# Scoring both heads of a pair on 64 queries at a time, with per-block masks and a reordered batch loop

### Which function is being tuned?

```python
band = (j > i) | (i - j > WINDOW)                   # i: query, j: key, WINDOW = 128
bias = where(band, NEG_INF, 0.0)
h = layer_norm(x, ln1_w, ln1_b)
q, k, v = (h @ Wq + bq), (h @ Wk + bk), (h @ Wv + bv)      # 16 heads of 16
scores = einsum('blhd,bmhd->bhlm', q, k) / sqrt(16) + bias
attn = softmax(scores)
ctx = einsum('bhlm,bmhd->blhd', attn, v)
x = x + ctx @ Wo + bo
x = x + gelu(layer_norm(x, ln2_w, ln2_b) @ W1 + b1) @ W2 + b2
```

### What was edited?

Queries are cut in 8 pieces of 64 (`HALF`), and `q_pad` holds, per pair, the 64 queries of the one head and the same 64 of the other side by side, piece after piece. One scoring matmul then takes 128 rows (64 queries x 2 heads) against the 192 keys that they can see. There are as many matmuls as before, 8 per pair. The fold takes 128 columns per bank and the maximum 256. `row_max` comes out with all maxima of half the heads in 32 columns, so one transpose per half replaces four, `max_out` copies 64 partitions of 128, and each copy of the maxima to `q_pad` moves 32 pieces of 512 bytes in place of 8 of 2 KB. Memory of `q_h` and `q_l` is written in the new order by the same instructions.

GpSimd's masks come block by block, two selects of 256 elements behind each of the exponentials kc 0 to 2: 6 selects per pair in place of 2, each block with its own wait. The last block's mask on VectorE is two predicated copies of 128. `context` waits in its first half only for the blocks kc 0 and 1, in its second for the rest.

Moves: on TensorE the q projection goes ahead of `context_to_rows` and the values projection behind it; head 0's scores and a quarter of a down projection go ahead of `project_out`; two quarters in place of one go ahead of `n2_transposes`. On ScalarE and VectorE the second half's q and k parts go ahead of the context's banks. On VectorE `outputs(d, 1)` goes ahead of head 3's maximum.

```diff
@@ masks (GpSimd)
-                    until(pool, exp_done, b, NT * (p + 1))
...
-                    for part, n, sign in ((same, 6, 1), (after, 6, -1)):
...
-                            base=0 if sign == 1 else WINDOW - P, pattern=[[0, n], [sign, P]],
...
+                    for kc in range(NT - 1):
+                        until(pool, exp_done, b, NT * p + kc + 1)
...
+                        for s, sign in ((0, 1), (1, -1)):
+                            done = nc.gpsimd.affine_select(
+                                out=block[:, s], in_=block[:, s], compare_op=ALU.is_ge, fill=0.0,
+                                base=0 if sign == 1 else WINDOW - P,
+                                pattern=[[sign * HALF, 2], [0, 2], [sign, HALF]], channel_multiplier=-sign)
+                        done.then_inc(probs_ready, 1)
@@ iteration (ScalarE)
                     values(b, 0)
+                    q_hi(b, 1)
                     values(b, 1)
+                    k_hi(b, 1)
                 if c is not None:
                     round_banks(c, cT_ready, mix_bank, cn_h, cTh_done)
-                if b is not None:
-                    q_hi(b, 1)
-                    k_hi(b, 1)
@@ head_max (VectorE)
-                    nc.vector.copy_predicated(keys[:, :, 0:P - 1],
-                                              wraps[:, 0:P - 1].unsqueeze(1).broadcast_to([P, 2, P - 1]),
-                                              keys[:, :, P + 1:2 * P]).then_inc(merged, 1)
+                    nc.vector.copy_predicated(keys[:, :, 0:HALF],
+                                              wraps_half[:, :].unsqueeze(1).broadcast_to([P, 2, HALF]),
+                                              keys[:, :, P:P + HALF]).then_inc(merged, 1)
...
-                    last = nc.vector.tensor_reduce(row_max[:, 2 * u:2 * u + 2, h], keys[:, :, 0:P + 1], AX_X, ALU.max)
+                    last = nc.vector.tensor_reduce(row_max[:, p, i:i + 2], keys[:, :, 0:P], AX_X, ALU.max)
@@ iteration (VectorE)
-                if c is not None:
-                    rest_of_banks(c, mix_bank, cn_h, cTh_done, cn_l, cTl_done)
                 if b is not None:
                     q_lo(b, 1)
                     k_lo(b, 1)
+                if c is not None:
+                    rest_of_banks(c, mix_bank, cn_h, cTh_done, cn_l, cTl_done)
...
+                    if d is not None:
+                        outputs(d, 1)
                     for h in range(LOW_AT, NH):
                         head_max(b, h)
-                        if h == LOW_AT and d is not None:
-                            outputs(d, 1)
@@ scores (TensorE)
-                for t in range(NT):
...
-                    last = mm(bank[:, c0 + lo:c0 + 2 * P], q_pad[0:MAX_ROW, p, h % 2, P * t:P * t + P],
-                              k_stack[0:MAX_ROW, p, P * (t - 1) + lo:P * (t + 1)], start=True, stop=True)
+                for i in range(4 * (h % 2), 4 * (h % 2) + 4):
...
+                    last = mm(bank[:, c0 + lo:c0 + P + HALF], q_pad[0:MAX_ROW, p, P * i:P * i + P],
+                              k_stack[0:MAX_ROW, p, HALF * (i - 2) + lo:HALF * (i + 1)], start=True, stop=True)
@@ context (TensorE)
+                until(pe, probs_ready, b, 3 * (2 * g + 1) + 2 + half)
+                if half == 1:
+                    until(pe, last_ready, b, 2 * g + 2)
                 if half == 0:
-                    until(pe, probs_ready, b, 2 * g + 2)
-                    until(pe, last_ready, b, 2 * g + 2)
@@ iteration (TensorE)
-                    project_v(b, 1)
+                    project_qk(b, 1, 0)
                     context_to_rows(c)
-                    project_qk(b, 1, 0)
+                    project_v(b, 1)
+                    project_qk(b, 1, 1)
                     context_transposes(c, b)
-                    project_qk(b, 1, 1)
+                    scores(b, 0, c)
+                    down(d, 2, 0, b)
                     project_out(c, 0)
                     project_out(c, 1)
-                    scores(b, 0, c)
-                    for part in range(4):
+                    for part in range(1, 4):
                         down(d, 2, part, b)
                     scores(b, 1, c)
                     scores(b, 2, c)
                     down(d, 3, 0)
+                    down(d, 3, 1)
                     n2_transposes(c)
-                    for part in range(1, 4):
+                    for part in range(2, 4):
                         down(d, 3, part)
```

More of the change, by code:

```diff
@@ L49 @@
 LOW_AT = 3
-NO_KEYS = (0, 1)
+HALF = P // 2
+NTH = L // HALF
 SLOTS = 4
@@ L74, in shape_constants @@
     parts["wraps"] = (k < q).astype(np.float32)
+    parts["wraps_half"] = (np.arange(HALF)[None, :] <= r[:, None] % HALF).astype(np.float32)
     parts["parity"] = np.stack([(r // HD) % 2 == 0, (r // HD) % 2 == 1], 1)
@@ L116, in build @@
         wraps = sb("wraps", [P, P], U32)
+        wraps_half = sb("wraps_half", [P, HALF], U32)
         columns = sb("columns", [P, 10])
@@ L150, in build @@
         ctxT = sb("ctxT", [P, 4, L])
-        maxT = ctxT[0:16, 0:2, :]
+        maxT = ctxT[:, 0, 0:P]
         res_23 = sb("res_23", [P, 2, D])
@@ L424, in attention @@
                         row = MAX_ROW + part
-                        sp.dma_start(q_pad[row:row + 1, 4 * half:4 * half + 4, :, :].bitcast(F32),
-                                     maxT[8 * part:8 * part + 8, half, :]).then_inc(max_rows[half], 16)
+                        sp.dma_start(q_pad[row:row + 1, 4 * half:4 * half + 4, :].bitcast(F32),
+                                     maxT[64 * half + 32 * part:64 * half + 32 * part + 32, :]).then_inc(max_rows[half], 16)
             def zero_slots(b):
@@ L600, in masks @@
                 for p in range(NPAIR):
-                    until(pool, exp_done, b, NT * (p + 1))
-                    apart(pool, "Pool")
-                    blocks = probs[:, p % 4, 0:12 * P].rearrange("p (a h q) -> p a h q", h=2, q=P)
-                    same, after = blocks[:, :, 0, :], blocks[:, :, 1, :]
-                    for part, n, sign in ((same, 6, 1), (after, 6, -1)):
-                        done = nc.gpsimd.affine_select(
-                            out=part, in_=part, compare_op=ALU.is_ge, fill=0.0,
-                            base=0 if sign == 1 else WINDOW - P, pattern=[[0, n], [sign, P]],
-                            channel_multiplier=-sign)
-                    done.then_inc(probs_ready, 1)
+                    for kc in range(NT - 1):
+                        until(pool, exp_done, b, NT * p + kc + 1)
+                        apart(pool, "Pool")
+                        block = probs[:, p % 4, 4 * P * kc:4 * P * (kc + 1)].rearrange(
+                            "p (s i h r) -> p s i h r", s=2, h=2, r=HALF)
+                        for s, sign in ((0, 1), (1, -1)):
[4 more added lines that the diff above has]
+                        done.then_inc(probs_ready, 1)
             pool.wait_ge(pool_step, 6)
@@ L717, in max_out @@
                 until(act, maxT_ready, b, half + 1)
-                nc.scalar.activation(maxT[:, half, :], mix_bank[half][0:16, :], ACT.Copy).then_inc(maxT_done, 1)
+                rows = slice(64 * half, 64 * half + 64)
+                nc.scalar.activation(maxT[rows, :], mix_bank[half][rows, 0:P], ACT.Copy).then_inc(maxT_done, 1)
             def exps(b, p):
@@ L1005, in last_masks @@
                 apart(dve, "DVE")
-                last = probs[:, p % 4, 12 * P:14 * P].rearrange("p (a q) -> p a q", q=P)
-                nc.vector.copy_predicated(last, wraps[:, :].unsqueeze(1).broadcast_to([P, 2, P]),
-                                          zeros[:, :].unsqueeze(1).broadcast_to([P, 2, P])).then_inc(last_ready, 1)
+                last = probs[:, p % 4, 12 * P:14 * P].rearrange("p (i h r) -> p i h r", h=2, r=HALF)
+                for h in range(2):
+                    done = nc.vector.copy_predicated(last[:, :, h, :], wraps[:, :].rearrange("p (i r) -> p i r", r=HALF),
+                                                     zeros[:, :].rearrange("p (i r) -> p i r", r=HALF))
+                done.then_inc(last_ready, 1)
             def q_lo(b, g):
@@ L1440, in max_transposes @@
                 until(pe, parts_done, b, half + 1)
-                for t in range(NT):
-                    last = nc.tensor.transpose(
-                        mix_bank[half][0:16, P * t:P * t + P],
-                        max_parts[:, t, half, :, :].bitcast(F32).rearrange("p a h -> p (a h)"), ident[:, :])
-                last.then_inc(maxT_ready, 1)
+                nc.tensor.transpose(mix_bank[half][:, 0:P],
+                                    max_parts[:, :, :, :].bitcast(F32).rearrange("p a c h -> p (a c h)"), ident[:, :])\
+                    .then_inc(maxT_ready, 1)
             def down(c, t, part, b=None):
```

61 lines of the change are left out of this document (34 added, 27 removed).

### Where does the old version spend its time?

One profiled execution on the slowest core, in us unless ns is written; L12 is line 12 of the kernel. 1 busy time (PEld: TensorE's weight loads), 2 busy tenths in 40 slices (PEclk: granted clock), 3 DMA queues, 4 the chain that ended last, 5 costly groups with the idle time before them and its releaser, 6 DMA issues.

```text
span 2491.3 us, 52836 instructions
## 1 busy us (share of the span) xinstructions
PE 2356.3 (95%) x15748; PEld 1881.1 (76%) x15749; DVE 1701.4 (68%) x4644; ACT 1105.3 (44%) x2072; POOL 1319.0 (53%) x1589
## 2 busy tenths in 40 slices
PE   6799999999999999999999999999999999997998
PEld 5577777777777777777777777777777777766776
DVE  5577777667766777777667766777777667753664
ACT  1244444444444444444444444444444444434654
POOL 2255555555555555555555555555555555552776
PEclk8699999999999999999999999999999999998999
DMA  6134444444444435445434434444444434442553
GB/s 159 17 81 104 103 102 103 96 93 87 89 88 89 88 89 103 103 102 103 96 92 88 88 89 88 89 89 103 103 102 103 96 92 87 88 84 98 187 187 103
DMA packets 149708, 245.99 MB, mean 99 GB/s; under 512 B 35234, under 2 KB 90914, under 8 KB 149666
## 3 DMA queue, kind: packets, MB, share of 16 engines
q1 hardware_dynamic: 136996, 211.93, 40.4%
q0 software_dynamic: 12672, 33.58, 3.7%
HBM read 58.72 MB, written 52.43 MB: 45 GB/s over the span
## 4 chain that ended last, share of the span: by engine, by line
PE 72%; DVE 14%; issue 9%; POOL 2%; SPq 1%; ACT 1%; DMA 1%; DVEq 0%; POOLq 0%; ACTq 0%
PE ffn_bank L1458 15%; PE ffn_bank L1309 14%; PE score_bank L1475 10%; PE mix_bank L1493 9%; PE score_bank L1407 6%; DVE row_max L1064 5%; PE mix_bank L1309 4%; DVE score_bank L1058 4%; PE score_bank L1309 4%; PE score_bank L1338 2%; DVE stats L841 2%; POOL out_rows L664 1%; PE ffn_bank L1646 1%; PE mix_bank L1416 1%; PE mix_bank L1365 1%
## 5 line engine op out<-in xcount | busy, mean ns | idle before, releaser
L727 ACT ACTIVATE probs<-score_bank 128x512 f32<-128x512 f32 (+1 forms) x1024 | 468.6, 549 | 242.5 <-PE score_bank L1475 239.5
L608 POOL TENSOR_SCALAR_AFFINE_SELECT probs<-probs 128x768 f32<-128x768 f32 x512 | 480.9, 968 | 137.5 <-ACT probs L727 137.1
L1458 PE MATMUL ffn_bank<-w,hidden 128*128 128x256 f32 x2048 | 482.8, 379 | 0.0
L1058 DVE COPY_PREDICATED score_bank<-wraps,score_bank 128x254 f32<-128x254 uint32 x1024 | 384.5, 421 | 114.4 <-PE score_bank L1407 104.2
L1458 PEld LDWEIGHTS ffn_bank<-w,hidden 128*128 128x128 f32 x2048 | 370.3, 190 | 42.9
L1064 DVE TENSOR_REDUCE row_max<-score_bank 128x2 f32<-128x258 f32 x1024 | 386.9, 421 | 0.0
L1407 PE MATMUL score_bank<-k_stack,q_pad 96*128 96x256 f32 (+1 forms) x2048 | 349.3, 297 | 35.8 <-DVE row_max L1064 26.5
L1407 PEld LDWEIGHTS score_bank<-k_stack,q_pad 96*128 96x128 f32 x2048 | 296.1, 193 | 99.7 <-DVE row_max L1064 58.8
L713 ACT ACTIVATE hidden<-ffn_bank,b_col 128x512 f32<-128x512 f32 x256 | 176.5, 690 | 371.4 <-PE ffn_bank L1309 327.9
L1475 PE MATMUL score_bank<-q_pad,k_stack 98*128 98x512 f32 (+1 forms) x1024 | 316.7, 414 | 1.3 <-DVE row_max L1064 0.8
L527 POOL TENSOR_TENSOR per_tile<-per_tile,minus_half 128x4 f32<-128x4 f32 x32 | 33.3, 1041 | 494.8 <-DVE per_tile L1045 494.8
(11 more groups left out here) (197 smaller groups left out, 3990.5 us busy)
## 6 DMA issues: line engine op xcount, KB each, us to landing
q_pad<-q_h SPq DMA_DIRECT2D x512, 128.0 KB, 2.4
k_stack<-k_h SPq DMA_DIRECT2D x512, 64.0 KB, 2.1
q_pad<-q_l SPq DMA_DIRECT2D x256, 128.0 KB, 2.4
attended<-shape_constants SPq DMA_DIRECT2D x32, 544.0 KB, 10.4
x_in<-in_L_attn_x SPq DMA_DIRECT2D x32, 512.0 KB
k_stack<-k_l SPq DMA_DIRECT2D x256, 64.0 KB, 2.0
hidden<-attended SPq DMA_DIRECT2D x18, 512.0 KB, 4.0
ctxT<-attended SPq DMA_DIRECT2D x8, 512.0 KB, 4.2
```

The costliest lines, as they stand in the source:

```text
L608: done = nc.gpsimd.affine_select(out=part, in_=part, compare_op=ALU.is_ge, fill=0.0, base=0 if sign == 1 else WINDOW - P, pattern=[[0, n], ...
L727: nc.scalar.activation(probs[:, p % 4, 4 * P * kc:4 * P * kc + n], score_bank[kc][:, 0:n], ACT.Exp, scale=SCALE).then_inc(exp_done, 1)
L1058: nc.vector.copy_predicated(keys[:, :, 0:P - 1], wraps[:, 0:P - 1].unsqueeze(1).broadcast_to([P, 2, P - 1]), keys[:, :, P + 1:2 * P]).then ...
L1458: last = mm(bank[:, D * (t % 2):D * (t % 2) + D], hidden[:, m, P * t:P * t + P], w2[:, m, :], start=m == 0, stop=m == NM - 1)
```

### How fast was the old version?

| what | value |
|---|---|
| median of 3 runs | 2490.78 us (2489.34 to 2493.04) |
| the profiled execution's own time | 2493.07 us |
| its span, first to last instruction | 2491.3 us |
| busy: TensorE, VectorE, ScalarE, GpSimd | 2356.3, 1701.4, 1105.3, 1319.0 us |
| granted TensorE clock, mean | 0.98 |

### Faster or slower?

Change in run time: -2.8%.

The changed kernel takes 2420.34 us (median of 4 runs, 2417.34 to 2423.02), the kernel before 2491.49 beside it (2489.34 to 2493.04): a ratio of 0.9715, with a 95% interval of 0.9698 to 0.9731. The forecast was 2422. The profiled execution has a span of 2418.9 us and a time of 2420.65; the granted clock is 0.98 as before. The total came out close to the forecast, but in part by luck: four terms of the sum were off, in both directions, by up to 0.6 us a period. The rest of this document takes the sum apart.

A forecast was written before the change was run, and what follows sets the result against it. TensorE was taken as the bound, though not alone. The terms sum to 2.23 us a period, times 30 is 67, plus 2 for the first batch: 69 us saved, 2422 against the median, range 2380 to 2478.

The forecast's parts named there:

- start of the pass: Before the first projection: the q projection fills PE's wait on the context's copy `ctxT`; gain 0.81 us a period.
- context to output projection: Around the output projection: rounding the context has slightly shorter cover on PE; loss 0.1 us a period.
- head 2's wait: PE's wait on head 0's maximum before head 2: both ends come earlier by the same step; change 0.
- `outputs(d, 1)` earlier: Up stage: `y` is ready before the second up projection, so PE's wait on it goes; gain 0.52 us a period.
- maxima on DVE: Up stage: a shorter fold removes nearly all PE's small waits on DVE; gain 0.7 us a period, bounds 0.4 and 0.75.
- scoring matmuls: Heads' scores on PE: weight loads set the pace, a head takes 0.46 us, not 0.48; gain 0.3 a period.
- transposes of the maxima: Up stage and attention start: six fewer transposes on PE, with `max_out` shrinking too; gain 0.6 us a period.
- masks: Attention stage: selects 0.39 us apart plus 2.3 of contention make PE wait before the last contexts; loss 0.6 a period.
- the rest: Strided writes of q's parts, strided reads in `context`, one fill fewer: between -0.2 and +0.3 us a period, taken as 0.
- the rival by which they do: Scoring on PE: moving columns set the pace, heads at 0.30 us add 2.6 a period; 2344 us, chance 0.07.
- The rival of GpSimd as the bound: Masks before the last contexts: dearer selects make the kernel slower, 2529 us at 0.46 each, 2639 at 0.54; chance 0.13.
- The maxima's rows late: Before `scores_T`: rows queued behind the zero fill could land 1 us late for PE; 2452 us, chance 0.10.

The follow-up runs named there:

- e1: Kernel before with only the moves on TensorE, ScalarE and VectorE, its own scoring, transposes and masks kept: 2464.45 us.
- e6: Changed kernel with `outputs(d, 1)` put back behind head 3's maximum on VectorE: 2426.45 us.
- e9: Changed kernel with head 0's maximum put ahead of the output projection's sums and second norm on VectorE: 2397.65 us.
- e3: Changed kernel with each scoring matmul moving 128 keys, leaving out 64 of the 192 visible: 2417.34 us.
- e8: Changed kernel with the second copy of the maxima taken over all 128 partitions instead of the upper 64: 2407.6 us.
- e12: Changed kernel with the two halves' maxima exchanged, so the copy between the exponentials starts at partition 0: 2407.7 us.
- e5: Changed kernel with the masks' old waits: selects behind a pair's last exponential, `context` waiting in its first half for both pairs: 2439.19 us.
- e7: Changed kernel with the zero fill issued behind the first half's rows of maxima on SyncE's queue: 2415.1 us.

### Why was the prediction right and where it wasn't?

The sum, step by step, in us a period. "Measured" is worked out from starts, stages and waits of the runs above, as the text below says; means are over the loop.

| step | forecast | measured |
|---|---|---|
| start of the pass | 0.81 | 0.88 |
| context to output projection | -0.1 | -0.09 |
| head 2's wait | 0 | -0.30 |
| `outputs(d, 1)` earlier | 0.52 | 0.55 |
| maxima on DVE | 0.7 | 0.7 |
| scoring matmuls | 0.3 | 0.3 |
| transposes of the maxima | 0.6 | 0.33 |
| masks | -0.6 | 0 |
| the rest | 0 | -0.11 |
| sum | 2.23 | 2.26 (period: 2.29) |

*Start of the pass, context and `y`* went as forecast. Before, the pass began here:

```profile
1073.28 0.50 PE L1309 MATMUL mix_bank<-wqkv_h,nT_h 128*128 128x256 f32 x2 [0.81 <-DVE ctxT L1084]
```

From the last contexts to the next projection PE took 2.53 us (1070.75 in the earlier trace rows to 1073.28) and takes 1.65 now (973.12 to 974.77): 0.88 by starts, a little over the 0.81 of the list. The output projection takes 3.30 in place of 3.13, since the rounding of the context is less well covered, and the k projection gives 0.08 back (1.41 in place of 1.49): a loss of 0.09. e1 takes 0.55 from the up stage, against 0.52 forecast for `y`. e6 adds that this price holds only beside the old maxima: with the new ones the move is worth 0.3.

*Head 2's wait* was priced at 0 on the reasoning that "both ends come earlier by the same step". That step of the prediction was wrong. Head 0's scores come earlier, but its maximum stands in VectorE's order behind the residual and the statistics, which depend on the output projection; PE reaches head 2 with less work between, because head 0 and a down quarter are already behind it. By waits, e1 loses (29.9 - 16.2) / 30 = 0.46, and the shorter fold and scores give 0.15 back. Starts agree: from head 1 to head 2 PE takes 1.36 us before, 1.81 in e1 and 1.62 in the change. e9 shows the cause by its removal: with head 0's maximum moved on VectorE too, the wait is gone. Most of what e9 gains was a wait in the kernel before already; the change made it 0.30 longer.

*Scoring matmuls.* The direction held: moving columns don't set the pace (e3), and the rival by which they do, 2344 us, is out. The size held as well, but not by its working. The head alone falls to 0.425, below the 0.46 taken, and the up projection behind it gets longer by some 0.03 (1.42 by starts, 1.39 in the earlier trace rows). An up projection with a head takes 1.849 on average where it took 1.867 in e1: 0.02 a head, 0.3 in 16, as forecast. The Trainium skill, "TensorE: Matmul & The Clock Gate", LDWEIGHTS, gives a load's time in ns as its stationary columns over 1.2, which makes 107 ns here and, as an estimate, 0.43 for a head; the trace agrees, with 0.42 from 997.24 to 997.66 in the changed kernel.

*Maxima on DVE.* From e1 to the changed kernel the up stage loses 1.23: 12 heads at 0.02 and 0.33 of transposes leave 0.66 for crumbs, close to the 0.7 forecast.

*Transposes.* Only the part in the up stage was gained. At the start of the attention stage PE saves 0.33 and the exponentials come hardly sooner: the next pair's come 2.17 us behind the first, 2.19 before. The term was mis-sized by its assumption that a shorter `max_out` would shorten ScalarE's chain; e8 and e12 show what took it, the start at partition 64, and that about 0.3 was there to be had (20.90 for the stage against 21.21).

*Masks.* The price of a select was right, the contention wasn't. GpSimd in the changed kernel, all selects (min/median/max ns), and in the batch shown:

```profile
L612 POOL TENSOR_SCALAR_AFFINE_SELECT probs<-probs x1536: 408/415/552, 71.2 to 2153.3; 128x256 f32<-128x256 f32 x192
...
1018.88 18.62 POOL L612 TENSOR_SCALAR_AFFINE_SELECT probs<-probs 128x256 f32<-128x256 f32 x48 [0.35 <-ACT probs L732]
```

A select takes 0.415 us (0.43 forecast), and 48 of them 18.62, contention included: 0.388 each, where the prediction had 0.39 and 2.3 us more on top. They end at 1037.50, 1.2 us before the last group's contexts at 1038.73, so PE waits for none. e5 shows how near it is: begun later by part of a pair's exponentials and waited for by the group, the same selects cost 0.58 a period. The rival of GpSimd as the bound named the right place to look and had the wrong price. The prediction expected the last group's `context` to name POOL as a regular wait; it does so once in the list, as in the kernel before (1.9 us there, 2.3 now).

*The maxima's rows late* was a rival at 2452 and came true as a fraction: three waits, 1.6 us in all, and 5 us by e7. The order of the queue was the cause, as that rival said. `scores_T` naming that DMA was one of the prediction's own signs of being wrong, and it appeared in 3 of 30 batches.

*The rest*, -0.11: with nothing gained from transposes and nothing lost to masks, the last stage should have come out unchanged, and it is 0.11 longer. Strided reads in `context` were named in the prediction as a possible cost; nothing was tried, and the cause stays open.

So the total stood because -0.30 for head 2, -0.27 for the transposes and -0.11 for the rest were met by +0.6 for masks. Nothing links them: that the forecast came within 2 us of the measurement is luck to that extent. The other five terms were right to within 0.1.

### What carries over to other kernels?

Where work is moved forward on one engine, look whether its consumer stands further forward on the next engine too: head 0's scores came 7 us before VectorE took them up, and one more line moved there was worth 23 us. Price a short instruction by the distance between two starts of like instructions around it, over many batches, and not by its own piece of the chain, since its neighbour may take back what it gives. And where a total comes out as forecast, take it apart all the same: here that led to three small edits worth 40 us.

### What did the runs show of the hardware that was not expected?

In this kernel, a copy on ScalarE that starts at partition 64, between exponentials that start at 0, overlaps neither of its neighbours: it begins 1.88 us behind the first of four exponentials and the next follows 0.29 after it, where the same copy at partition 0 begins 1.71 behind and the next follows after 0.16 (e12). That is 0.30 a batch, some 10 of the 13 us that e8 and e12 gain. The Trainium skill, "ScalarE: Activation LUTs", What ACT_TABLE_LOAD costs, says that activations back to back overlap by about 93 ns; in the trace of e12 the copy of 0.28 overlaps the next exponential by 0.12, a little more, and in the changed kernel the copy of 0.27 by nothing. The first half's copy, which stands between other work of ScalarE, starts at 0 in e8 and at 64 in e12, and the two kernels take the same time: there it costs nothing.

GpSimd's selects met less contention with VectorE in all than was forecast. The longest is longer than the median by as much in proportion as before (552 ns against 415; 1137 against 865 in the earlier trace rows), but 48 together came to 0.388 us each with all of it included, where 0.39 and 2.3 us on top of 48 had been taken.
